# Other places for the zeros, the mask, the second batch's keys and the next queries at the beginning of a fused attention and expert kernel

### What is the reference?

```python
# x [2,1024,256], ctx [2,154,256], 16 heads of 16, 8 experts, top 2, hidden 1024
x = x + tanh(g_xattn) * cross_attention(layernorm(x), ctx, ctx, mask, Wq, bq, Wk, bk, Wv, bv)
#   scores = q k^T / 16, -inf where mask == 1; softmax over the 154 keys; then times v
x = x + tanh(g_ffn) * moe(layernorm(x))
#   moe: shared gelu MLP + sum over the top 2 of 8 experts of gate * gelu MLP
```

### What does the change do?

The zeros become one part of `fc_lo`, set by VectorE, and GpSimd issues both batches' zero fills on its own queue: the first batch's once the first rows have landed, ahead of its first power, the second batch's after the fourth power. The mask comes in three loads: group 0's share ahead of the row loads, the rest of the first batch after the first key pieces, the second batch's later. The key pieces go pair by pair. The high and low parts of the second batch's keys are made inside group 0 (units 3 and 6). Group 1's queries are stacked ahead of the second batch's key pieces. Late row loads go into group 1, the second batch's value blocks into group 2. Some buffers take other places (`v_f`, `vr_f`, half of `mask_i`).

```diff
 # SyncE
-  sp.dma_start(mask_i[:, :, :], mask...).then_inc(ld_m, 16)
-  sp.wait_ge(zeros_set, 1)
-  sp.dma_start(vx[0]..., prob[...][:, 0:HALVES * NCH * P]).then_inc(vx_zero[0], 16)
+  def load_mask(n, b, t0, t1):
+      sp.dma_start(mask_i[b][:, t0:t1], mask[b]...[:, t0:t1]).then_inc(ld_m[n], 16)
+  load_mask(0, 0, 0, GT)
   for g in (2, 3):
       load_rows(g, ld_x_more)
 ...
   def stack_k(b):
       sp.wait_ge(k_hi_ready, b + 1)
-      for i in range(NS // 2):
-          for part in (0, 1):
-              k_piece(sp, part, b, i, ...)
-      sp.wait_ge(k_lo_ready, b + 1)
-      for i in range(NS // 2):
-          k_piece(sp, 2, b, i, ...)
-      for i in range(NS // 2, NS):
+      for i in range(NS):
           for part in (0, 1, 2):
+              if (i, part) == (0, 2):
+                  sp.wait_ge(k_lo_ready, b + 1)
               k_piece(sp, part, b, i, ...)
 ...
   stack_k(0)
+  load_mask(1, 0, GT, TILES // B)
   sp.wait_ge(v_added, 2)
   blocks_of_v(0)
 ...
       load_v(0, hf)
+  stack_q(1)
+  load_mask(2, 1, 0, TILES // B)
   stack_k(1)
-  stack_q(1)
-  for g in range(4, GROUPS):
-      load_rows(g, ld_x_rest)
-  sp.wait_ge(consts, 1)
-  for h in range(HALVES):
-      sp.dma_start(vx[1, h]..., zeros...).then_inc(vx_zero[1], 16)
-  blocks_of_v(1)
-  (b2_all loads)
 ...
       if g:
           stack_q(g + 1)
+      if g == 1:
+          for late_g in range(4, GROUPS):
+              load_rows(late_g, ld_x_rest)
+      if g == 2:
+          blocks_of_v(1)
+          (b2_all loads)
 # GpSimd
+  def zero_v(b):
+      pool.wait_ge(zeros_set, 1)
+      for h in range(HALVES):
+          pool.dma_start(vx[b, h]..., zeros).then_inc(vx_zero[b], 16)
+  pool.wait_ge(ld_x, 16)
+  zero_v(0)
   power(0)
   power(1)
   first_q(pool, (2, 3), q_first)
-  with pool.Fori(2, 2 * GROUPS) as n:
+  power(2)
+  power(3)
+  zero_v(1)
+  with pool.Fori(4, 2 * GROUPS) as n:
       power(n)
 # TensorE, scores
   if g == BG and n == 0 and i == 0:
+      pe.wait_ge(mask_ready, 3)
 # ScalarE
   exps(g, u)
+  if g == 0 and u == 3:
+      k_high(1)
 ...
-  if u == 10 and g == 1:
-      act.wait_ge(vx_in[1], VX_WRITES)
 ...
-  if u == NS and not g:
-      act.wait_ge(mask_ready, 2)
 ...
   first_q(act, (0, 1), q_in)
-  k_high(1)
 ...
-  act.wait_ge(vx_zero[0], VX_ZEROS[0])
 # VectorE
-  V.memset(prob[...][:, 0:HALVES * NCH * P], 0.0).then_inc(zeros_set, 1)
+  V.memset(zeros, 0.0).then_inc(zeros_set, 1)
 ...
-  dve.wait_ge(ld_x_next, 16)
-  norm_stats(tiles_of(1))
   k_sums(0)
+  dve.wait_ge(ld_x_next, 16)
+  norm_stats(tiles_of(1))
   k_low(0)
   q_lo_of(0)
   first_norm(1)
-  dve.wait_ge(ld_m, 16)
-  masks(0, GT)
+  masks(0, 0, 0, GT)
   k_sums(1)
-  masks(GT, TILES)
-  k_low(1)
   def work_ahead(u):
+      if u == 6:
+          k_low(1)
+      if u == 12:
+          masks(1, 0, GT, TILES // B)
 ...
+  if u == 4 and g == 2:
+      masks(2, 1, 0, TILES // B)
 ...
   if u == 14 and g == 1:
       dve.wait_ge(tanh_ready, 1)
-      dve.wait_ge(vx_in[1], VX_WRITES)
```

More of the change, by code:

```diff
@@ L121, in build @@
         ident_r = sb("ident_r", [P, P], FP32R)
-        zeros = sb("zeros", [P, D])
         head_rows = sb("head_rows", [P, HH])
@@ L161, in build @@
         fc_lo = placed("fc_lo", KC, HID, FC_OVER)
+        zeros = fc_lo.rearrange("p k n -> p (k n)")[:, 0:NCH * P].bitcast(FP32)
         attention = ExitStack()
@@ L188, in tmp @@
             return early.enter_context(nc.sbuf_tensor(name, shape, dt))
-        v_f = tmp("v_f", [P, B, D])
-        vr_f = tmp("vr_f", [KVR, B, D])
+        v_f, vr_f = raw_pj[0][:, 0:B], raw_pj[0][0:KVR, B:2 * B]
+        mask_i = [tmp("mask_i", [P, TILES // B, KV], INT32)]
+        mask_i.append(raw_fc[0].rearrange("p k n -> p (k n)")[:, 0:TILES // B * KV].bitcast(INT32).rearrange("p (t k) -> p t k", k=KV))
         bv_row = tmp("bv_row", [P, D])
@@ L195, in build @@
         ctx_b = tmp("ctx_b", [KVR, B, D])
-        mask_i = tmp("mask_i", [P, TILES, KV], INT32)
         wk_t = tmp("wk_t", [P, KC, D])
@@ L275, in build @@
         ld_x = sem("ld_x")
-        ld_m = sem("ld_m")
+        ld_m = [sem(f"ld_m_{i}") for i in range(3)]
         ld_small = sem("ld_small")
@@ L285, in build @@
         VX_WRITES = 16 * 2 * HALVES
-        VX_ZEROS = [16, 16 * HALVES]
+        VX_ZEROS = 16 * HALVES
         consts = sem("consts")
@@ L485, in _ @@
                 sp.dma_start(b1_rows[NE * HC:(NE + 1) * HC, :], bfc_s.rearrange("(c p) -> c p", p=P)).then_inc(ld_b1, 16)
-                sp.dma_start(mask_i[:, :, :], mask.rearrange("b (t p) k -> p (b t) k", p=P)).then_inc(ld_m, 16)
-                sp.wait_ge(zeros_set, 1)
-                sp.dma_start(vx[0].rearrange("h (p a) f -> (h p) (a f)", p=P // HALVES),
-                             prob[:, :, :].rearrange("p s n -> p (s n)")[:, 0:HALVES * NCH * P]).then_inc(vx_zero[0], 16)
+                def load_mask(n, b, t0, t1):
+                    sp.dma_start(mask_i[b][:, t0:t1], mask[b].rearrange("(t p) k -> p t k", p=P)[:, t0:t1]).then_inc(ld_m[n], 16)
+                load_mask(0, 0, 0, GT)
                 def load_rows(g, landed):
@@ L500, in blocks_of_v @@
                 def blocks_of_v(b):
-                    sp.wait_ge(vx_zero[b], VX_ZEROS[b])
+                    sp.wait_ge(vx_zero[b], VX_ZEROS)
                     for hf in range(HALVES):
@@ L511, in stack_k @@
                     sp.wait_ge(k_hi_ready, b + 1)
-                    for i in range(NS // 2):
-                        for part in (0, 1):
-                            k_piece(sp, part, b, i, k_next if b else k_in[i])
-                    sp.wait_ge(k_lo_ready, b + 1)
-                    for i in range(NS // 2):
-                        k_piece(sp, 2, b, i, k_next if b else k_in[i])
-                    for i in range(NS // 2, NS):
+                    for i in range(NS):
                         for part in (0, 1, 2):
+                            if (i, part) == (0, 2):
+                                sp.wait_ge(k_lo_ready, b + 1)
                             k_piece(sp, part, b, i, k_next if b else k_in[i])
@@ L544, in _ @@
                     load_v(0, hf)
+                stack_q(1)
+                load_mask(2, 1, 0, TILES // B)
                 stack_k(1)
-                stack_q(1)
-                for g in range(4, GROUPS):
-                    load_rows(g, ld_x_rest)
-                sp.wait_ge(consts, 1)
-                for h in range(HALVES):
-                    sp.dma_start(vx[1, h].rearrange("(p c a) f -> p c (a f)", p=P, a=D // P),
-                                 zeros[:, :].unsqueeze(1).to_broadcast([P, NCH * P // D, D])).then_inc(vx_zero[1], 16)
-                blocks_of_v(1)
-                sp.dma_start(b2_all[:, 0:NE, :], bproj.rearrange("(a e) n -> a e n", a=1).to_broadcast([P, NE, D])).then_inc(ld_b2, 16)
-                sp.dma_start(b2_all[:, NE, :], bproj_s.rearrange("(a n) -> a n", a=1).to_broadcast([P, D])).then_inc(ld_b2, 16)
                 def load_fc(slot, w):
@@ L578, in _ @@
                         stack_q(g + 1)
+                    if g == 1:
[3 more added lines that the diff above has]
+                        blocks_of_v(1)
+                        sp.dma_start(b2_all[:, 0:NE, :], bproj.rearrange("(a e) n -> a e n", a=1).to_broadcast([P, NE, D])).then_inc(ld_b2, 16)
+                        sp.dma_start(b2_all[:, NE, :], bproj_s.rearrange("(a n) -> a n", a=1).to_broadcast([P, D])).then_inc(ld_b2, 16)
                     if g == BG - 1:
@@ L648, in _ @@
         def _(pool):
-            nc.gpsimd.memset(zeros[:, :], 0.0).then_inc(consts, 1)
+            pool.sem_inc(consts, 1)
             nc.gpsimd.memset(ident[:, :], 0.0).then_inc(c_pool, 1)
@@ L696, in power @@
                 nc.gpsimd.tensor_tensor(rstd[:, :], veps[:, :], neg_half[:, :], ALU.pow).then_inc(rstd_ready, 1)
+            def zero_v(b):
+                pool.wait_ge(zeros_set, 1)
+                for h in range(HALVES):
+                    pool.dma_start(vx[b, h].rearrange("(p c) f -> p (c f)", p=P), zeros).then_inc(vx_zero[b], 16)
+            pool.wait_ge(ld_x, 16)
+            zero_v(0)
             power(0)
@@ L1066, in q_hi_of, with k_high @@
                 last.then_inc(q_his, 1)
+            def k_high(b):
+                for hf in range(HALVES):
+                    act.wait_ge(k_added, b * HALVES + hf + 1)
+                    for a in range(NH):
+                        last = A(k_hi[:, b, hf, a], k_t[:, b, hf], ACT.Copy, scale=of_pair[:, a:a + 1])
+                last.then_inc(k_hi_ready, 1)
             def exps(g, u):
@@ L1140, in _ @@
             hi_of(y1t_hi[:, :, :], 0)
[L1142 to L1147, removed]
             act.wait_ge(pair_ready, 1)
@@ L1369, in logits_of @@
                 V.tensor_reduce(logits[:, bass.ds(g * GT, GT), :], sums, axis=AX.X, op=ALU.add).then_inc(m_free, 1)
-            V.memset(prob[:, :, :].rearrange("p s n -> p (s n)")[:, 0:HALVES * NCH * P], 0.0).then_inc(zeros_set, 1)
+            V.memset(zeros, 0.0).then_inc(zeros_set, 1)
```

(8 more changed lines are left out.)

### What did one profiled run look like?

The page is one execution under the profiler, slowest core; times in us unless marked ns, Lnnn a source line. Parts: engine busy times, 40 slices in busy tenths (PEclk is TensorE's granted clock), DMA queues, the critical chain, the costliest instruction groups (busy, mean ns, idle before and its releaser), DMA issues.

```text
span 567.9 us, 13263 instructions
## 1 busy us (share of the span) xinstructions
PE 518.3 (91%) x4255; PEld 471.8 (83%) x4255; DVE 466.4 (82%) x1111; ACT 372.8 (66%) x1143; POOL 145.6 (26%) x178
## 2 busy tenths in 40 slices
PE   5678898998979989799999999999999999999993
PEld 4566476676667679799999999999999999999993
DVE  4665677877886789997899989998999899988588
ACT  2378788888897963213777867787787577765330
POOL 2300000000000012002154545455365445532100
PEclk9879899999998999979999999999999999999997
DMA  7876521237211111180467778677785677661653
GB/s 206 262 166 182 179 61 41 68 91 241 60 35 41 38 39 38 39 296 20 158 198 250 253 211 288 205 250 257 223 284 196 229 227 240 218 195 38 204 170 102
DMA packets 72094, 92.32 MB, mean 163 GB/s; under 512 B 11637, under 2 KB 59381, under 8 KB 71797
## 3 DMA queue, kind: packets, MB, share of 16 engines
q1 hardware_dynamic: 67829, 81.71, 45.6%
q0 software_dynamic: 3936, 9.71, 5.9%
q10 hardware_dynamic: 288, 0.39, 0.3%
HBM read 72.27 MB, written 12.24 MB: 149 GB/s over the span
## 4 chain that ended last, share of the span: by engine, by line
PE 54%; issue 33%; DVE 9%; ACT 1%; DMA 1%; POOL 1%; POOLq 0%; SPq 0%; DVEq 0%; ACTq 0%
PE scores L971 22%; PE products_pv L986 11%; PE turned L986 11%; PE misc L971 7%; DVE X L1696 2%; PE turned L957 1%; DVE pj_lo L1438 1%; DMA w<-in_L_xattn_Wv_dram 1%; DVE ht_lo L1460 1%; DVE ht_hi L1454 1%; DVE fc_lo L1316 1%; ACT h_f L1174 1%; PE misc L1033 1%; POOL q_rows L411 1%; PE scores L768 0%
## 5 line engine op out<-in xcount | busy, mean ns | idle before, releaser
L1077 ACT ACTIVATE prob<-scores,negmax 128x154 f32<-128x154 f32 x256 | 97.4, 400 | 28.5 <-DVE negmax L1268 27.8
L1174 ACT ACTIVATE h_f<-scores,b_now 128x256 f32<-128x256 f32 (+1 forms) x186 | 73.6, 447 | 63.5 <-PE scores L971 44.5
L971 PE MATMUL scores<-rows_turned_hi,fc_hi 128*128 128x256 f32 (+1 forms) x372 | 104.2, 280 | 1.2 <-DVE fc_lo L1316 1.1
L971 PE MATMUL scores<-rows_turned_lo,fc_hi 128*128 128x256 f32 (+1 forms) x372 | 103.7, 279 | 0.0
L971 PE MATMUL scores<-rows_turned_hi,fc_lo 128*128 128x256 f32 (+1 forms) x372 | 103.7, 279 | 0.0
L1107 ACT ACTIVATE pj_hi<-raw_pj 128x512 fp32r<-128x512 f32 x100 | 60.3, 628 | 47.4 <-PE turned L986 46.6
L1268 DVE TENSOR_REDUCE negmax<-scores 128x2 f32<-128x308 f32 x128 | 59.1, 472 | 35.3 <-PE scores L844 34.3
L1460 DVE TENSOR_TENSOR ht_lo<-h_f,ht_hi 128x512 fp32r<-128x512 f32 (+1 forms) x124 | 78.0, 629 | 3.4
L986 PE MATMUL products_pv<-pj_hi,ht_hi 128*128 128x256 f32 x248 | 72.5, 292 | 4.2 <-DVE ht_lo L1460 4.0
L971 PEld LDWEIGHTS scores<-rows_turned_hi,fc_hi 128*128 128x128 f32 x372 | 70.4, 189 | 2.6 <-issue 2.6
L971 PEld LDWEIGHTS scores<-rows_turned_hi,fc_lo 128*128 128x128 f32 x372 | 70.6, 190 | 0.0
(11 more groups left out here) (214 smaller groups left out, 1392.8 us busy)
## 6 DMA issues: line engine op xcount, KB each, us to landing
raw_pj<-in_L_ffn_Wproj_dram SPq DMA_DIRECT2D x46, 512.0 KB, 5.1
raw_fc<-in_L_ffn_Wfc_dram SPq DMA_DIRECT2D x23, 1024.0 KB, 5.2
q_rows<-q_hi SPq DMA_DIRECT2D x56, 64.0 KB, 2.0
vs<-v_blocks SPq DMA_DIRECT2D x4, 640.0 KB, 4.8
z_of_choice<-z_rows SPq DMA_DIRECT2D x4, 640.0 KB, 7.5
X<-in_x_dram SPq DMA_DIRECT2D x8, 256.0 KB, 4.7
x_rows<-y SPq DMA_DIRECT2D x8, 256.0 KB, 2.1
raw_fc<-in_L_ffn_Wfc_s_dram SPq DMA_DIRECT2D x2, 1024.0 KB, 5.9
```

The lines of the kernel that those rows point to most:

```text
L971: last = mm(h_bank[p][:, c * BN:c * BN + tiles * P], w[:, k, hid], xx[:, k, 0:tiles * P], start=k == 0 and i == 0, stop=k == KC - 1 and i ...
L1077: last = A(prob[:, n, h * KV:(h + 1) * KV], s_bank[(g * UNITS + u) % S_BANKS][:, (h - h0) * KV:(h - h0 + 1) * KV], ACT.Exp, bias=negmax[:, ...
L1174: last = A(h_f[:, p, c, 0:tiles * P], h_bank[p][:, c * BN:c * BN + tiles * P], ACT.Gelu_apprx_tanh, bias=b1_now[:, par, 2 * p + c:2 * p + ...
```

### How long did it take before?

| | |
|---|---|
| median of 3 runs | 566.97 us (566.1 to 569.76) |
| the profiled execution, its own time | 569.66 us |
| its span in the profile | 567.9 us |
| PE busy | 518.3 us (91%) |
| DVE busy | 466.4 us (82%) |
| ACT busy | 372.8 us (66%) |
| POOL busy | 145.6 us (26%) |
| mean granted clock of TensorE | 0.973 |

### Did it help?

New time over old: 0.9885, so faster.

The changed kernel took 561.82 us (561.54 to 562.29) against 568.37 us of the kernel before on the same chip (566.10 to 571.32): 6.55 us less, a ratio of 0.9885 with a 95% interval of 0.9846 to 0.9924. The forecast was 561.0 us. The profiled execution took 561.78 us, its span is 560.0 us.

A forecast was written before the change was run, and what follows sets the result against it. TensorE was taken to bound the kernel from its first scores on. Gains of 3.6 (start), 0.9 (group 0) and 1.4 us (group 1) summed to 5.9 us, giving 561.0 us, between 557.8 and 565.2.

The forecast's parts named there:

- an earlier start: Ahead of group 0: TensorE's first scores come at 22 to 22.5 us, capped by its own work, a gain of 3.6 us.
- a shorter group 0: Group 0 (22.05 us): no clock fall once idle time goes, against second-batch high key parts moved in; gain 0.9 us.
- a wait that goes from group 1: Group 1 (22.83 us): its wait for the second batch's value blocks goes, for some 1.4 us.
- The mechanism of the earlier start: Before the first scores: 1078 KB of mask leave the full DMA queues ahead of the keys, 3.1 us at 346 GB/s.
- The way to no gain that the prediction named: Start: first queries queue behind GpSimd's 1280 KB of zeros, first scores wait as before, group 0 costs 1.5 us more: 568.5 us.

### Why the prediction came out as it did

The forecast of 561.0 us lay 0.8 us under the measured 561.82 us. It had added 3.6 us for an earlier start, 0.9 us for a shorter group 0 and 1.4 us for a wait that goes from group 1. The second was too high and the third too low, and they do not add as it had them; that the total still came out close is in part luck.

The main cause is that the second batch's value blocks no longer hold group 1. In the kernel before, SyncE's queue has them in DRAM at about 63 us, and ScalarE waits for them in group 1 although their values belong to the second batch. In the code, the buffers `v_f` and `vr_f` that the blocks are copied from lie in memory that later buffers take over; the change moves them elsewhere and takes the wait out. With the wait, the turn that ends group 1 comes at about the same time wherever group 1 begins; without it, group 1 takes about 20.7 us:

| kernel | group 1 begins, us | ends, us | takes, us | median, us |
|---|---|---|---|---|
| before, first profile | 48.55 | 71.38 | 22.83 | 568.37 |
| before, second profile | 46.65 | 70.21 | 23.56 | one run, 567.04 |
| changed, but with that wait | 43.82 | 70.92 | 27.10 | 569.21 |
| before, that part of the change alone | 47.38 | 68.25 | 20.87 | 564.65 |
| changed, whole mask ahead of the keys | 48.38 | 68.98 | 20.60 | 564.88 |
| changed | 43.98 | 64.57 | 20.59 | 561.82 |

The medians come from more than one chip: beside the third and the fifth row the kernel before took 568.69 us, beside the fourth 569.16 us.

- The mechanism of the earlier start, that the mask's 1078 KB held the first key and query pieces in full DMA queues, held: the DMA share from 14.00 to 21.40 us fell from 1.05 to 0.86, and with the whole mask put back ahead of the keys, these pieces landed after 7.5 and 8.4 us and not after 3.1 and 3.8 us, the first scores started at 26.00 us and not at 21.05 us, and the kernel took 564.88 us, 3.1 us more than changed. The prediction had 3.6 us for the start as a whole, 3.1 us of it for these bytes. From before to changed the first scores moved by 4.81 us; 3.6 us of that are the wait behind the preparation (4.46 us before, 0.89 us changed). The other 1.2 us are an earlier end of the preparation (21.39 us before, 20.16 us changed), and a second profile of the unchanged kernel ended it at 19.62 us, so nothing shows that they belong to the change; they are why the first scores came at 21.05 us, ahead of the 22 to 22.5 us forecast.
- That this 3.6 us stood in the sum as a gain of its own is the step that failed. With the early start kept and the value blocks' wait put back, the kernel took 569.21 us against 568.69 us of the kernel before: nothing of the start was left. (The changed order of SyncE's queue was kept there too, so this is the start as the change makes it.) The terms were summed as if independent, though the first gain would have run into the wait that the third term removes.
- That group 1's wait is worth 1.4 us was too low. This part alone, without the earlier start, took the kernel from 569.16 us to 564.65 us, 4.5 us; the profiles show 2.0 to 2.7 us of it in group 1, and the place of the rest stays open. The 0.61 us of waiting in the first profile of the kernel before was a poor measure of it, because that execution came late to the wait; another waited 2.20 us. In both, TensorE's granted clock also stood at 0.5 (1.2 GHz) for about 3 us behind the wait, after TensorE had stood idle for 0.62 and 0.76 us in the one and for 2.22 us in the other; in the changed kernel it stayed at 1.00 (2.4 GHz) through group 1.
- Group 0 was to gain 0.9 us, since the clock should not fall. It lost 0.52 us. TensorE still stood idle, 0.89 us before the first scores and 1.74 us before the second, whose last key piece was issued 1.9 us behind the first pair's, and the clock stood at 0.5 from about 23.5 to 30.2 us. Part of what the first scores gained went into that second wait: from the first profile of before to the changed kernel, the first scores moved by 4.81 us, the second by 3.89 us. Group 0 is counted from a turn that follows the first scores, so this wait lies in it and makes up the loss: from that turn to the second scores it took 2.34 us against 1.14 us, and from the second scores to its end 20.23 us against 20.91 us. That the second batch's key parts cost group 0 something could not be shown: put back ahead of it, they left the kernel at 562.33 us.
- The way to no gain that the prediction named, that GpSimd's zeros would hold up the first queries, did not come: the query pieces that GpSimd issued landed after 2.9 and 3.5 us (4.0 and 5.6 us before), and with those 1280 KB on SyncE's queue instead the kernel took 562.30 us. The Trainium skill says in "DMA: Bandwidth & Descriptors", section "Issuing engines are not separate DMA queues", that DMAs started by different engines run on the same 16 DMA engines and interleave; this run agrees, with 0.5 us of difference, inside the spread of its own executions (560.60 to 562.43 us).
- Of the 7.9 us between the two spans, 1.4 us is no part of the change: a fall of the clock in group 7 of the first profile, absent in the second profile of the same kernel.

How the other 2.8 us between that part alone (564.65 us) and the changed kernel (561.82 us) divide among the mask, the order of the key pieces and the earlier key sums was not tried piece by piece, and the two were measured on different chips; the mask put back is worth 3.1 us by itself.

### What carries over to other kernels?

Before an earlier start is added to a sum, follow the stages behind it to the next wait whose end does not move along with it, here a DMA chain on a queue of its own pace that ended at 63 us: a wait of 0.6 us in the trace was here the limit of what was gained ahead of it. Two such gains have to be tried together and each alone, since here the earlier start with the wait kept gave nothing, the released wait 4.5 us, and both 6.6 us. Large transfers that nobody needs yet belong behind the small ones that the first computation waits for.

### What did the runs show of the hardware?

The start of the kernel before varied by 1.7 us between two executions with equal code. At 10 us the same 128 x 128 transposes of the context took 0.48 us in the first and 0.33 us in the second, while the granted clock shows 1.00 in both: the column does not show this difference, the durations do. TensorE's timelines of the first and of the second profile of before:

```profile
10.49 0.48 PE L774 MATMUL turned<-ident,ctx_a 128*128 128x128 f32 x1
```

```profile
10.08 0.33 PE L774 MATMUL turned<-ident,ctx_a 128*128 128x128 f32 x1
```

The clock also fell in the middle of steady work, with no idle time of TensorE longer than 0.94 us in the 6 us before, and only in one of two profiles of the same code. These are the stretches of group 7 in the first and the second profile of before (length, busy us of PE, PEld, DVE, ACT and POOL with instructions, granted clock, DMA share, GB/s):

```profile
172.00:176.00 4.00, 4.00 (x21) 3.76 (x20) 0.88 (x4) 3.21 (x16) 0.00 (x0) 0.57 0.36 87
```

```profile
170.00:174.00 4.00, 3.51 (x32) 3.10 (x35) 2.42 (x6) 4.00 (x20) 0.00 (x0) 1.00 0.38 95
```
